# Growing the mixed sums of layer 1 in a PSUM bank, two bases at a time

## The chip, the cores and the metric

The kernel runs on one core of one Trainium2 chip. The metric is device time in microseconds (us). Before the change three runs gave 4489.93 us as their median (4488.4 to 4491.97).

## What is computed

A graph network of two relational convolutions, a linear map by node type, and a mixture-of-experts feed-forward layer, on 6250 nodes with 256 features, 206,250 edges, 8 relations and 8 experts. What matters here is the second convolution and what follows it:

```python
def _rgcn_conv(x, edge_index, edge_type, basis, comp, root, bias):
    W = jnp.einsum('rb,bde->rde', comp, basis)
    h = jnp.einsum('nd,rde->nre', x, W)
    ...
    mean = sums / jnp.maximum(cnt, 1.0)[:, None]
    agg = mean.reshape(n, R, -1).sum(axis=1)
    return agg + x @ root + bias
...
for e in range(E):
    h = jax.nn.gelu(jnp.einsum('bsd,dh->bsh', xn, W1[e]) + b1[e], approximate=False)
    y_e = jnp.einsum('bsh,hd->bsd', h, W2[e]) + b2[e]
    y = y + y_e * w_full[..., e, None]
```

There are 4 basis matrices. Since each relation's weight is a sum of the four with the coefficients `comp`, the kernel first adds up, for each basis b, the eight relations' means times `comp[r, b]`, and only then multiplies by the four bases: 4 products in place of 8. These four sums are the "mixed" sums of this document.

## The kernel before

Nodes are worked on in 49 pairs of blocks, 128 nodes each. Layer 0 runs first for all pairs (to about 2245 us), then layer 1 with everything behind it. In layer 1 the passes of one loop overlap three pairs: while pair y is gathered and summed, pair a = y - 1 goes through transform, root, linear map by type, two layer norms and the router, and pair r = y - 2 through the eight experts. All feature matrices are fp32.

The parts, by engine, in layer 1 (line numbers are those of the kernel before):

- POOL issues the indirect gathers of source rows (L643). TensorE sums them by relation and node into banks 0 and 1 with one-hot matrices (L1477).
- VectorE scales these sums by the inverse counts into `scaled` (L1119), then `mix_bases` forms `mixed`, 32 instructions a pair: one for each relation r and basis b. Those of r = 0 write (TENSOR_SCALAR, L1074), the other 28 multiply and add onto what stands (SCALAR_TENSOR_TENSOR, L1076). Both sides are in SBUF.
- TensorE's `transform` multiplies `mixed` by the bases into columns 0 to 255 of bank T (L1519). VectorE adds the root term (L1154), ACT applies the ReLU (L783), TensorE multiplies by the five type weights (L1549, L1550), VectorE picks by mask (L1167) and does the two layer norms (L1145 to L1150).
- Experts: `up` (L1574) makes the hidden rows, ACT the GELU (L811), `down` (L1587) the outputs, and VectorE adds them, weighted, onto the running output (L1215, one `expert` call each). The outputs of even and odd experts take turns in two banks, so `down(e)` waits on the semaphore `y_acc` until `expert(e - 2)` has been added.

The order on each engine is written out by hand: `dense` on TensorE and on ACT, `body` on VectorE. `body` cuts the 32 mixing instructions into pieces that stand between the other work: 0 to 3 and 4 to 7 around the router's `margin`, 8 to 15 before expert 4, 16 to 23 before expert 5, and 24 to 31 at the end. Expert 5 (and expert 0) is also where VectorE first builds the one-hot matrices of the next pair (L1095, L1097), ahead of its own add.

`Chain.link` puts a semaphore on an instruction and makes the next VectorE instruction wait for it; it is how the kernel orders a write before a read on VectorE itself. Before the change there is a link behind each four mixing instructions (all four bases of one relation), seven a pair.

Of the kernel before, what the change touches and what calls it, by code (L numbers as in the profile page):

```python
# [6 lines left out]
ALU = mybir.AluOpType  # L7
ACT = mybir.ActivationFunctionType
# [6 lines left out]
P = 128  # L15
N, D, E, R, NBASIS, TYPES = 6250, 256, 206250, 8, 4, 5
EXPERTS, HID = 8, 512
EPS = 1e-5
HALVES = D // P
# [20 lines left out]
PARTS = 3  # L40
MROWS = (BLOCKS + 1) * SLOTS
SPARE = BLOCKS * SLOTS + P
MIXES = R * NBASIS
# [27 lines left out]
def build(nc, x, src, dst, etype, ntype, basis0, comp0, root0, bias0, basis1, comp1, root1, bias1,  # L71
          lin_w, lin_b, gamma, beta, Wr, br, W1, b1, W2, b2, out):
    with ExitStack() as ctx:
# [25 lines left out]
        mixed = sb("mixed", [P, NBASIS, HALVES, P], F32)  # L99
        scaled = sb("scaled", [P, 2, HALVES, R, P], F32)  # L100
# [8 lines left out]
        xnext = spare[:, 3 * D:4 * D].rearrange("p (k n) -> p k n", k=HALVES)  # L109
# [9 lines left out]
        ident = sb("ident", [P, P], F32)  # L119
# [18 lines left out]
        zn = sb("zn", [P, D], F32)  # L138
# [12 lines left out]
        wf_parts = sb("wf_parts", [P, PARTS, 32], BF16)  # L151
# [3 lines left out]
        wfT_b = wfT[0:PARTS * 32, 0:P // 2].bitcast(BF16)  # L155
# [81 lines left out]
        T, T2, C = bank[2], bank[3], bank[4]  # L237
        HP = bank[4:6]
        YP = bank[6:8]
        ROOTED = bank[5]  # L240
        LG = T2[:, 384:384 + EXPERTS]


        raw_in = [sem(f"raw_in{i}") for i in range(3)]
# [76 lines left out]
        lg_read = sem("lg_read")  # L321
        wf_done = sem("wf_done")
        wfT_ps = sem("wfT_ps")
        wfT_done = sem("wfT_done")
# [379 lines left out]
        def _(act_):  # L704
            sc = nc.scalar
# [113 lines left out]
            def dense(a=None, r=None):  # L819
                if r is not None:  # L820
                    gelu(r, 0)
                    gelu(r, 1)
                if a is not None:
                    relu(1, a + PAIRS, a)
                if r is not None:
                    gelu(r, 2)
                if a is not None:
                    deviation(a, 0)
                    deviation(a, 1)
                if r is not None:  # L830
                    gelu(r, 3)
                if a is not None:
                    act_.wait_ge(znT_done, START + a + 1)
                    if not isinstance(a, int) or a > 0:
                        act_.wait_ge(lg_done, a)
                    for k in range(HALVES):
                        last = sc.activation(xnext[:, k, :], T2[:, k * P:(k + 1) * P], ACT.Identity,
                                             bias=beta_sb[:, k:k + 1], scale=gamma_sb[:, k:k + 1])
                    last.then_inc(xnext_done, 1)
                if r is not None:  # L840
                    gelu(r, 4)
                if a is not None:
                    act_.wait_ge(margin_done, a + 1)
                    sc.activation(soft[:, 1:2], soft[:, 0:1], ACT.Tanh, scale=0.5).then_inc(tanh_done, 1)
                if r is not None:
                    gelu(r, 5)
                    gelu(r, 6)
                    act_.wait_ge(wfT_ps, r + 1)
                    sc.activation(wfT_b, T2[0:PARTS * 32, 256:256 + P], ACT.Copy).then_inc(wfT_done, 1)
                    gelu(r, 7)  # L850
                if a is not None:
                    act_.wait_ge(xnext_done, a + 1)
                    sc.activation(xnT[:, :, :], xnext[:, :, :], ACT.Copy).then_inc(xnT_done, 1)
# [8 lines left out]
        def _(dve):  # L862
            v = nc.vector
# [201 lines left out]
            def mix_bases(G, first=0, last_=MIXES, at=0):  # L1065

                if first == 0:
                    dve.wait_ge(tr_done, G)
                    dve.wait_ge(sc_ready, G * 2 + (START + 2))
                for j in range(first, last_):  # L1070
                    r, b = divmod(j, NBASIS)
                    s = comp_sb[1][:, r * NBASIS + b:r * NBASIS + b + 1]
                    if r == 0:
                        ins = v.tensor_scalar(mixed[:, b, :, :], scaled[:, at, :, r, :], s, None, ALU.mult)  # L1074
                    else:
                        ins = v.scalar_tensor_tensor(out=mixed[:, b, :, :], in0=scaled[:, at, :, r, :],  # L1076
                                                     scalar=s, in1=mixed[:, b, :, :], op0=ALU.mult, op1=ALU.add)
                    if b == NBASIS - 1 and r < R - 1:
                        ch.link(ins)
                if last_ == MIXES:  # L1080
                    ins.then_inc(mixed_ready, 1)
# [186 lines left out]
            def second_layer():  # L1268

                def body(at, a=None, r=None, y=None, x=None):  # L1270

                    if r is not None:
                        expert(r, 0, x)
                    elif x is not None:
                        plain(1)
                        one_hots(0, x + PAIRS)
                    if a is not None:
                        masks(a)
                        add_root(a)
                    if r is not None:  # L1280
                        expert(r, 1)
                    if a is not None:
                        typed(a)
                    if r is not None:
                        expert(r, 2)
                    if y is not None:
                        scale(1, 1, y + PAIRS, y, at)
                        mix_bases(y + PAIRS, 0, 4, at)
                    if a is not None:
                        margin(a)  # L1290
                    if y is not None:
                        mix_bases(y + PAIRS, 4, 8, at)
                    if r is not None:
                        expert(r, 3)
                    if a is not None:
                        route(a)
                    for e, (first, last_) in ((4, (8, 16)), (5, (16, 24))):
                        if y is not None:
                            mix_bases(y + PAIRS, first, last_, at)
                        if r is not None:  # L1300
                            expert(r, e, x if e == 5 else None)
                    if r is None and x is not None:
                        plain(3)
                        one_hots(1, x + PAIRS)
                    if r is not None:
                        expert(r, 6)
                    if x is not None:
                        scale(1, 0, x + PAIRS, x, 1 - at)
                    if r is not None:
                        add_biases(r)  # L1310
                        expert(r, 7)
                    if a is not None:
                        take_weights(a)
                    if y is not None:
                        mix_bases(y + PAIRS, 24, MIXES, at)

                plain(1)
                one_hots(0, PAIRS)
                plain(3)
                one_hots(1, PAIRS)  # L1320
                scale(1, 0, PAIRS, 0)
                body(0, y=0, x=1)
                body(1, a=0, y=1, x=2)
                base = ch.base + ch.n
                per = 5 + 4 + 4 + (R - 1)
                with dve.Fori(1, PAIRS // 2) as p2:
                    for at in range(2):
                        p = p2 * 2 + at
                        ch.begin(p * per + (base - 2 * per))
                        body(at, a=p - 1, r=p - 2, y=p, x=p + 1)  # L1330
                        assert ch.n == per, ch.n
                ch.begin(base + per * (PAIRS - 3))
                body(0, a=PAIRS - 2, r=PAIRS - 3, y=PAIRS - 1)
                body(1, a=PAIRS - 1, r=PAIRS - 2)
                body(0, r=PAIRS - 1)
# [12 lines left out]
        def _(pe):  # L1348
            t = nc.tensor
# [145 lines left out]
            def transform(layer, G, p):  # L1495
                if layer == 0:
# [12 lines left out]
                    last.then_inc(tr_done, 1)  # L1509
                    return  # L1510
                pe.wait_ge(mixed_ready, p + 1)
                if not isinstance(p, int) or p > 1:
                    pe.wait_ge(b2_added, p)
                for o_ in range(HALVES):
# [38 lines left out]
            def turn_normed(q):  # L1553
                pe.wait_ge(zn_done, q + 1)
                for k in range(HALVES):
                    last = t.transpose(T2[:, k * P:(k + 1) * P], zn[:, k * P:(k + 1) * P], ident[:, :])
                last.then_inc(znT_done, 1)

            def logits(q):
# [32 lines left out]
            def dense(block_of=None, a=None, r=None, y=None, x=None):  # L1592
# [43 lines left out]
                if r is not None:  # L1636
                    pe.wait_ge(wf_done, r + 1)
                    if a is not None:
                        pe.wait_ge(lg_read, a + 1)
                    t.matmul(T2[0:PARTS * 32, 256:256 + P], wf_parts[:, :, :].rearrange("p j c -> p (j c)"),  # L1640
                             ident_b[:, :], start=True, stop=True).then_inc(wfT_ps, 1)
                downs(5, RUN)
                ups(7, RUN)
# [80 lines left out]
```

## Time and profile before

| | |
|---|---|
| median of three runs | 4489.93 us |
| the profiled execution | 4488.59 us |
| its span | 4486.8 us |
| TensorE's granted clock, mean | 0.808 |
| POOL, TensorE, VectorE, ACT busy | 72%, 84%, 57%, 20% |

```profile
## 2 busy tenths in 40 slices
PE   2577777777777777777749999999999999999999
DVE  6544444444444444444347767676776767677674
POOL 1777777777777777777577777777777777777771
PEclk6566666666666666666659999999999999999999
```

Each digit is the busy share of one fortieth of the span. The left half is layer 0: TensorE (PE) waits there and its granted clock is low. The right half is layer 1: PE is busy throughout, at the full clock, and VectorE (DVE) for some seven tenths. Shares of the page cover both halves; what the change touches lies in the right half alone.

### The profile page before, as it was taken

What the parts mean: (1) busy time and instruction counts of PE and PEld (TensorE: products, weight loads), DVE (VectorE), ACT (ScalarE), POOL (GpSimd) and SP (SyncE); (2) the same over time, 40 slices, a digit from 0 to 9 for tenths busy, and PEclk for the clock granted to TensorE, in tenths of its full rate; (3) what the DMA queues carried; (4) which work ended last, traced back from release to release, by engine and by line L of the source; (5) the groups of instructions that cost most, each with busy time, mean ns of one, the idle gap of its engine ahead of it and who ended that gap; (6) DMA issues with size and microseconds to landing.
All of it is one profiled execution on the core that took longest, in us unless ns stands there. A gap on an engine that the chain in (4) does not pass through costs nothing.

```text
span 4486.8 us, 123997 instructions
## 1 busy us (share of the span) xinstructions
PE 3789.1 (84%) x39540; PEld 3353.5 (75%) x39541; DVE 2570.1 (57%) x7050; ACT 884.6 (20%) x2488; POOL 3241.5 (72%) x3388
## 2 busy tenths in 40 slices
PE   2577777777777777777749999999999999999999
PEld 2466666666666666666638999999999999999998
DVE  6544444444444444444347767676776767677674
ACT  5000000000000000000003333333333333333333
POOL 1777777777777777777577777777777777777771
PEclk6566666666666666666659999999999999999999
DMA  7566656565565665665566666666656666666661
GB/s 231 166 195 199 188 169 170 166 171 169 166 170 167 169 170 166 171 168 168 139 173 173 172 173 173 173 175 173 173 172 172 173 172 176 173 172 173 172 173 30
DMA packets 359934, 762.14 MB, mean 170 GB/s; under 512 B 130183, under 2 KB 183148, under 8 KB 359697
## 3 DMA queue, kind: packets, MB, share of 16 engines
q0 software_dynamic: 215360, 663.86, 52.0%
q1 hardware_dynamic: 130421, 81.69, 6.9%
q10 hardware_dynamic: 14112, 16.06, 1.0%
q8 instruction: 24, 0.39, 0.0%
q14 instruction: 17, 0.14, 0.0%
HBM read 725.56 MB, written 35.78 MB: 170 GB/s over the span
## 4 chain that ended last, share of the span: by engine, by line
PE 67%; issue 12%; POOL 9%; DMA 6%; DVE 4%; SPq 0%; ACT 0%; POOLq 0%; DVEq 0%; ACTq 0%
PE bank L1574 16%; PE bank L1587 15%; PE bank L1477 12%; POOL slot L643 9%; PE bank L1507 8%; PE bank L1473 4%; DMA slot<-table,idx 4%; PE bank L1519 4%; PE bank L1549 3%; PE bank L1550 2%; DVE inv L1110 2%; PE bank L1504 1%; DMA off<-off_d 1%; DVE scaled L1119 1%; DMA table<-ffn_w 0%
## 5 line engine op out<-in xcount | busy, mean ns | idle before, releaser
L643 POOL DMA_INDIRECT slot<-table,idx x3354 | 3219.6, 960 | 1070.7 <-issue 970.8
L1477 PE MATMUL bank<-hot,slot 128*128 (+1 forms) x21168 | 1148.5, 203 | 65.6 <-DMA slot<-table,idx 54.6
L1477 PEld LDWEIGHTS bank<-hot,slot 128*128 128x128 bf16 x21168 | 926.9, 105 | 127.7 <-issue 71.8
L1473 PE MATMUL bank<-hot,ones_b 128*128 x1764 | 388.5, 220 | 519.8 <-DMA slot<-table,idx 195.7
L1574 PE MATMUL bank<-root_sb,ffn_w 128*128 128x128 f32 x6272 | 773.9, 278 | 0.0
L1473 PEld LDWEIGHTS bank<-hot,ones_b 128*128 128x128 bf16 x1764 | 180.8, 103 | 779.5 <-issue 761.3
L1587 PE MATMUL bank<-ffn_w,act 128*128 128x256 f32 x3136 | 759.5, 385 | 1.3 <-DVE root_sb L1215 1.0
L1574 PEld LDWEIGHTS bank<-root_sb,ffn_w 128*128 128x128 f32 x6272 | 741.9, 192 | 8.0
L1587 PEld LDWEIGHTS bank<-ffn_w,act 128*128 128x128 f32 x3136 | 564.8, 190 | 63.3 <-issue 1.4
L1109 DVE TENSOR_SCALAR inv<-bank 128x512 f32<-128x512 f32 x98 | 67.7, 691 | 926.4 <-PE bank L1477 846.8
L1076 DVE SCALAR_TENSOR_TENSOR mixed<-scaled,comp_sb,mixed 128x256 f32<-128x256 f32 x1372 | 573.4, 479 | 10.5
L811 ACT ACTIVATE act<-bank,small 128x128 f32<-128x128 f32 x1568 | 445.9, 368 | 591.4 <-PE bank L1574 565.4
L1119 DVE TENSOR_TENSOR scaled<-bank,inv 128x512 f32<-128x512 f32 (+1 forms) x392 | 378.8, 1042 | 90.8 <-PE bank L1477 48.7
L1110 DVE RECIPROCAL inv<-inv 128x512 f32<-128x512 f32 x98 | 328.6, 3353 | 3.3
L1091 DVE TENSOR_SCALAR hot<-iota_b,rel 128x56 bf16<-128x56 bf16 x1872 | 280.9, 256 | 8.5 <-DMA off<-off_d 8.1
L783 ACT ACTIVATE hcur<-bank,small 128x128 f32<-128x128 f32 x98 | 30.6, 363 | 1224.2 <-PE bank L1507 1132.0
L1507 PE MATMUL bank<-scaled,basis_sb 128*128 (+1 forms) x1568 | 256.0, 317 | 0.0
L1507 PEld LDWEIGHTS bank<-scaled,basis_sb 128*128 128x128 f32 x1568 | 241.7, 235 | 0.0
L1215 DVE SCALAR_TENSOR_TENSOR root_sb<-bank,wfull,root_sb 128x256 f32<-128x256 f32 x343 | 165.7, 483 | 99.9 <-PE bank L1587 92.6
L1519 PE MATMUL bank<-mixed,basis_sb 128*128 128x128 f32 x1568 | 188.7, 279 | 0.0
L1519 PEld LDWEIGHTS bank<-mixed,basis_sb 128*128 128x128 f32 x1568 | 180.6, 193 | 0.0
L1167 DVE SCALAR_TENSOR_TENSOR rest<-bank,tmask,rest 128x256 f32<-128x256 f32 x196 | 94.8, 484 | 115.1 <-PE bank L1550 115.1
(178 smaller groups left out, 2874.4 us busy)
## 6 DMA issues: line engine op xcount, KB each, us to landing
slot<-table,idx POOLq DMA_INDIRECT x3354
inv<-inv_d SPq DMA_DIRECT2D x98, 256.0 KB
table<-parts ACTq DMA_DIRECT2D x49, 192.0 KB
ffn_w<-in_L_ffn_W_dram SPq DMA_DIRECT2D x16, 512.0 KB, 6.0
table<-ffn_w SPq DMA_DIRECT2D x6, 1344.0 KB, 7.2
typed_x_d<-zn ACTq DMA_DIRECT2D x49, 128.0 KB
zn<-in_x_dram SPq DMA_DIRECT2D x48, 128.0 KB
root_sb<-typed_x_d SPq DMA_DIRECT2D x48, 128.0 KB
```

The lines of the kernel that those rows point to most:

```text
L643: gp.indirect_dma_start(out=slot[:, k, :], out_offset=None, in_=table[layer], in_offset=bass.IndirectOffsetOnAxis(ap=idx[:, h, k:k + 1], a ...
L811: last = sc.activation(act[:, e % 2, c, :], HP[e % 2][:, c * P:(c + 1) * P], ACT.Gelu, bias=b1_sb[:, e * HCH + c:e * HCH + c + 1])
L1076: ins = v.scalar_tensor_tensor(out=mixed[:, b, :, :], in0=scaled[:, at, :, r, :], scalar=s, in1=mixed[:, b, :, :], op0=ALU.mult, op1=ALU.add)
L1091: last = v.tensor_scalar(hot[:, h, k, :], iota_b[:, :], rel[:, h, k:k + 1], None, ALU.is_equal)
L1110: ch.link(v.reciprocal(iv, iv))
L1119: last = v.tensor_tensor(scaled[:, at, k, :, h * BD:(h + 1) * BD].rearrange("p a r n -> p a n r"), S[k][:, :].rearrange("p (a n r) -> p a ...
L1473: t.matmul(C[:, at], ones_b[:, :], oh, start=(k == 0), stop=(k == TILES - 1), skip_group_check=True)
L1477: last = t.matmul(S[f][:, at], slot[:, k, q * D + f * P:q * D + (f + 1) * P], oh, start=(k == 0 and q == 0), stop=(k == TILES - 1 and q == ...
L1507: last = t.matmul(T[:, cols], relation(r, k, cols), scaled[:, at, k, r, :], start=False, stop=(k == HALVES - 1 and r == R - 1))
L1519: last = t.matmul(T[:, o_ * P:(o_ + 1) * P], basis_sb[:, b, k, o_ * P:(o_ + 1) * P], mixed[:, b, k, :], start=(n == 1), stop=(n == NBASIS ...
L1574: last = t.matmul(HP[e % 2][:, c * P:(c + 1) * P], w1_sb[:, e, k, c * P:(c + 1) * P], xnT[:, k, :], start=(k == 0), stop=(k == HALVES - 1))
L1587: last = t.matmul(YP[e % 2][:, 0:D], act[:, e % 2, c, :], w2_sb[:, e, c, :], start=(c == 0), stop=(c == HCH - 1))
```

## The change

Bank T2 (bank 3) becomes the place where the mixed sums grow. It holds 512 fp32 columns, so two bases of 256 columns fit, and the order of the 32 instructions is turned: first bases 0 and 1 over all eight relations, then bases 2 and 3. Relations 0 to 6 write to and read from the bank; relation 7 reads the bank and writes the finished sum to `mixed` in SBUF. Since every second instruction now reads what the one two before it wrote, there is a link behind every second instruction: 15 a pair instead of 7. The link that counted 7 counts 2 * 8 - 1 = 15.

What stood in T2 in layer 1 moves to the columns 256 to 511 of T: the turned rows before the router, the logits (last eight columns) and the turned routing weights. `transform`, which writes T, gets a wait that the previous pair's logits have been read.

```diff
-        LG = T2[:, 384:384 + EXPERTS]
+        TURNED = T[:, D:2 * D]
+        LG = T[:, 2 * D - EXPERTS:2 * D]
+
+        def grown(b):
+
+            return T2[:, b % 2 * D:(b % 2 + 1) * D].rearrange("p (k n) -> p k n", k=HALVES)
...
                 for j in range(first, last_):
-                    r, b = divmod(j, NBASIS)
+                    r, b = j % (2 * R) // 2, j // (2 * R) * 2 + j % 2
                     s = comp_sb[1][:, r * NBASIS + b:r * NBASIS + b + 1]
+                    acc = grown(b)
+                    to = acc if r < R - 1 else mixed[:, b, :, :]
                     if r == 0:
-                        ins = v.tensor_scalar(mixed[:, b, :, :], scaled[:, at, :, r, :], s, None, ALU.mult)
+                        ins = v.tensor_scalar(to, scaled[:, at, :, r, :], s, None, ALU.mult)
                     else:
-                        ins = v.scalar_tensor_tensor(out=mixed[:, b, :, :], in0=scaled[:, at, :, r, :],
-                                                     scalar=s, in1=mixed[:, b, :, :], op0=ALU.mult, op1=ALU.add)
-                    if b == NBASIS - 1 and r < R - 1:
+                        ins = v.scalar_tensor_tensor(out=to, in0=scaled[:, at, :, r, :],
+                                                     scalar=s, in1=acc, op0=ALU.mult, op1=ALU.add)
+                    if j % 2 == 1 and j < MIXES - 1:
                         ch.link(ins)
...
-                per = 5 + 4 + 4 + (R - 1)
+                per = 5 + 4 + 4 + (2 * R - 1)
...
                 pe.wait_ge(mixed_ready, p + 1)
+                if not isinstance(p, int) or p > 0:
+                    pe.wait_ge(lg_read, p)
...
-                    last = t.transpose(T2[:, k * P:(k + 1) * P], zn[:, k * P:(k + 1) * P], ident[:, :])
+                    last = t.transpose(TURNED[:, k * P:(k + 1) * P], zn[:, k * P:(k + 1) * P], ident[:, :])
```

The other hunks replace T2 by TURNED where ACT reads the turned rows and weights, and where TensorE writes the turned weights.

The order on VectorE (DVE), inside the loop over pairs, from the first mixing piece to the router. Before: (`comp_sb` is the coefficient, REGISTER_ALU of L68 is a link's wait, `lg` the router's logits)

```order
368 L1119 TENSOR_TENSOR scaled<-bank,inv 128x64x8 x2
369 L1074 TENSOR_SCALAR mixed<-scaled,comp_sb 128x256 x4
370 L68 REGISTER_ALU
371 L1176 TENSOR_TENSOR lg<-bank,br_sb 128x8
```

And now:

```order
377 L1126 TENSOR_TENSOR scaled<-bank,inv 128x64x8 x2
378 L1081 TENSOR_SCALAR bank<-scaled,comp_sb 128x256 x2
379 L68 REGISTER_ALU
380 L1083 SCALAR_TENSOR_TENSOR bank<-scaled,comp_sb,bank 128x256 x2
381 L68 REGISTER_ALU
382 L1183 TENSOR_TENSOR lg<-bank,br_sb 128x8
```

Four first writes became two first writes, a link and two adds. The other two first writes moved to the piece before expert 5. That piece before, from expert 4's add to expert 5's (`hot` is the one-hot matrix; the second `root_sb` row is expert 5):

```order
394 L1215 SCALAR_TENSOR_TENSOR root_sb<-bank,wfull,root_sb 128x256
395 L1217 REGISTER_ALU
396 L1076 SCALAR_TENSOR_TENSOR mixed<-scaled,comp_sb,mixed 128x256 x4
397 L68 REGISTER_ALU
398 L1076 SCALAR_TENSOR_TENSOR mixed<-scaled,comp_sb,mixed 128x256 x4
399 L68 REGISTER_ALU
400 L870 MEMSET idle 128x1
...
407 L1097 TENSOR_TENSOR hot<-iota_b,bank 128x1008
408 L1086 UNCONDITIONAL_BRANCH
409 L1215 SCALAR_TENSOR_TENSOR root_sb<-bank,wfull,root_sb 128x256
```

And now:

```order
411 L1222 SCALAR_TENSOR_TENSOR root_sb<-bank,wfull,root_sb 128x256
412 L1224 REGISTER_ALU
413 L1081 TENSOR_SCALAR bank<-scaled,comp_sb 128x256 x2
414 L68 REGISTER_ALU
415 L1083 SCALAR_TENSOR_TENSOR bank<-scaled,comp_sb,bank 128x256 x2
416 L68 REGISTER_ALU
417 L1083 SCALAR_TENSOR_TENSOR bank<-scaled,comp_sb,bank 128x256 x2
418 L68 REGISTER_ALU
419 L1083 SCALAR_TENSOR_TENSOR bank<-scaled,comp_sb,bank 128x256 x2
420 L68 REGISTER_ALU
421 L875 MEMSET idle 128x1
...
430 L1222 SCALAR_TENSOR_TENSOR root_sb<-bank,wfull,root_sb 128x256
```

Eight mixing instructions with two links became eight with four, all of them ahead of expert 5's add. No other instruction of any engine changes its place.

## Rows read from the trace of the kernel before

**Rows 1.** Busy time by stretch: layer 0, layer 1, one pass, a disturbed pass, the end.
```profile
core 0: us, PE busy (x) PEld busy (x) DVE busy (x) ACT busy (x) POOL busy (x), PEclk, DMA share, GB/s
1000.00:2000.00 1000.00, 760.30 (x7839) 629.87 (x7837) 437.51 (x1148) 33.40 (x94) 756.79 (x799) 0.64 0.60 169
...
3000.00:3043.55 43.55, 43.55 (x470) 40.61 (x469) 31.48 (x89) 15.48 (x45) 33.15 (x34) 1.00 0.61 173
3741.37:3786.31 44.94, 44.24 (x470) 40.97 (x469) 31.64 (x89) 15.65 (x45) 34.28 (x36) 1.00 0.60 172
4398.00:4437.00 39.00, 37.95 (x260) 35.04 (x259) 26.99 (x81) 15.68 (x45) 0.00 (x0) 1.00 0.02 5
```

**Rows 2.** Waits in 2400 to 4380 us, PE, then DVE: total, times, longest.
```profile
PE bank L1477 <- DMA slot<-table,idx: 0.9, 3, 0.4
...
DVE hcur L1154 <- PE bank L1519: 175.0, 45, 4.7
DVE root_sb L1215 <- PE bank L1587: 59.7, 85, 1.2
```

**Rows 3.** DVE in time, one pass: start, length, idle before. Router's rows left out.
```profile
2956.77 0.48 DVE L1215 SCALAR_TENSOR_TENSOR root_sb<-bank,wfull,root_sb 128x256 f32<-128x256 f32 x1 [0.19 <-PE bank L1587]
2959.51 1.33 DVE L1074 TENSOR_SCALAR mixed<-scaled,comp_sb 128x256 f32<-128x256 f32 x4
2960.91 0.17 DVE L1176 TENSOR_TENSOR lg<-bank,br_sb 128x8 f32<-128x8 f32 x1
2961.74 1.67 DVE L1076 SCALAR_TENSOR_TENSOR mixed<-scaled,comp_sb,mixed 128x256 f32<-128x256 f32 x4
2963.44 0.48 DVE L1215 SCALAR_TENSOR_TENSOR root_sb<-bank,wfull,root_sb 128x256 f32<-128x256 f32 x1
2964.77 3.38 DVE L1076 SCALAR_TENSOR_TENSOR mixed<-scaled,comp_sb,mixed 128x256 f32<-128x256 f32 x8
2968.71 3.38 DVE L1076 SCALAR_TENSOR_TENSOR mixed<-scaled,comp_sb,mixed 128x256 f32<-128x256 f32 x8
2972.76 1.20 DVE L1097 TENSOR_TENSOR hot<-iota_b,bank 128x1008 bf16<-128x1008 bf16 x1
2973.88 0.48 DVE L1215 SCALAR_TENSOR_TENSOR root_sb<-bank,wfull,root_sb 128x256 f32<-128x256 f32 x1
2979.05 3.38 DVE L1076 SCALAR_TENSOR_TENSOR mixed<-scaled,comp_sb,mixed 128x256 f32<-128x256 f32 x8
```

**Rows 4.** PE's weight loads (PEld) in time, around down(7) of that pass.
```profile
2973.89 0.73 PEld L1477 LDWEIGHTS bank<-hot,slot 128*128 128x128 bf16 x18
2974.55 1.59 PEld L1587 LDWEIGHTS bank<-ffn_w,act 128*128 128x128 f32 x8
```

**Rows 5.** A pass without slack: DVE's write at 2346.71, the weight load that waited.
```profile
2346.71 0.41 DVE L1150 TENSOR_SCALAR zn<-zn,mv,rstd 128x256 f32<-128x256 f32 x1
2347.17 0.20 PEld L1556 LDWEIGHTS bank<-ident,zn 128*128 128x128 f32 x2 [3.61 <-DVE zn L1150]
```

**Rows 6.** Two mixing instructions of DVE: no link between them; with a link.
```profile
3009.08 0.88 DVE L1076 SCALAR_TENSOR_TENSOR mixed<-scaled,comp_sb,mixed 128x256 f32<-128x256 f32 x2
...
3009.47 1.00 DVE L1076 SCALAR_TENSOR_TENSOR mixed<-scaled,comp_sb,mixed 128x256 f32<-128x256 f32 x2
```

**Rows 7.** DVE's groups by form: shapes, count, busy us, mean ns.
```profile
L1109 DVE TENSOR_SCALAR inv<-bank 128x512 f32<-128x512 f32 x98 | 67.7, 691 | 926.4 <-PE bank L1477 846.8 <-issue 79.6
...
L1057 DVE TENSOR_SCALAR basis_sb<-linw_sb,small 128x512 f32<-128x512 f32 x4 | 1.7, 483 | 0.0
...
L1154 DVE TENSOR_TENSOR hcur<-bank,featT 128x256 f32<-128x256 f32 x49 | 20.8, 424 | 197.8 <-PE bank L1519 197.8
L1221 DVE TENSOR_TENSOR root_sb<-root_sb,bank 128x256 f32<-128x256 f32 x49 | 19.9, 406 | 0.1
...
L1097 DVE TENSOR_TENSOR hot<-iota_b,bank 128x1008 bf16<-128x1008 bf16 x92 | 110.7, 1204 | 3.2
```

**Rows 8.** PE's transform in the first pass and in a later one.
```profile
2330.94 5.59 PE L1519 MATMUL bank<-mixed,basis_sb 128*128 128x128 f32 x32
...
2985.03 3.82 PE L1519 MATMUL bank<-mixed,basis_sb 128*128 128x128 f32 x32
```

More of the change, by code:

```diff
@@ L836, in dense @@
                     for k in range(HALVES):
-                        last = sc.activation(xnext[:, k, :], T2[:, k * P:(k + 1) * P], ACT.Identity,
+                        last = sc.activation(xnext[:, k, :], TURNED[:, k * P:(k + 1) * P], ACT.Identity,
                                              bias=beta_sb[:, k:k + 1], scale=gamma_sb[:, k:k + 1])
@@ L848, in dense @@
                     act_.wait_ge(wfT_ps, r + 1)
-                    sc.activation(wfT_b, T2[0:PARTS * 32, 256:256 + P], ACT.Copy).then_inc(wfT_done, 1)
+                    sc.activation(wfT_b, TURNED[0:PARTS * 32, 0:P], ACT.Copy).then_inc(wfT_done, 1)
                     gelu(r, 7)
@@ L1639, in dense @@
                         pe.wait_ge(lg_read, a + 1)
-                    t.matmul(T2[0:PARTS * 32, 256:256 + P], wf_parts[:, :, :].rearrange("p j c -> p (j c)"),
+                    t.matmul(TURNED[0:PARTS * 32, 0:P], wf_parts[:, :, :].rearrange("p j c -> p (j c)"),
                              ident_b[:, :], start=True, stop=True).then_inc(wfT_ps, 1)
```

## The prediction

> **What bounds the kernel now.** First the busy times by stretch [rows 1]. In layer 0 TensorE is busy 760 of 1000 us at a granted clock of 0.64. The change leaves layer 0 alone, so its time stands. In layer 1 a pass over one pair takes 43.55 us, and TensorE's busy time in it is 43.55 us at a granted clock of 1.00, while VectorE is busy 31.48 us and POOL 33.15. By this TensorE is the bound of layer 1, and a VectorE edit could cost or give nothing.
>
> Second the waits of 2400 to 4380 us, which are 45 such passes [rows 2]. TensorE's matmuls wait 0.9 us in all for gathers and nowhere for VectorE. VectorE waits for TensorE: 3.9 us a pass at the root add (175.0 over 45), and 0.7 us for expert outputs, some two a pass. So nothing that makes VectorE quicker can gain more than about a microsecond; the question is where VectorE, if slower, is late.
>
> Third the order in time of one pass [rows 3, 4]. VectorE last waits for TensorE ahead of expert 2's add, at 2956.77 (0.19 us). From there it works through without waiting for matmuls: scaling, mixing instructions 0 to 23 in pieces of 4, 4, 8 and 8, the router, one one-hot build, and expert 5's add at 2973.88. That add ends at 2974.36, and `down(7)` on TensorE needs it (`y_acc`): its first weight load stands at 2974.55. That is 0.19 us behind, after 17.59 us of VectorE work. Is that slack? A weight load that had really been waiting, for a write that ended at 2346.71 + 0.41 = 2347.12, began at 2347.17 [rows 5], so 0.05 is the signal's own way, and 0.14 us is left. TensorE is thus fully busy but with VectorE on its heels once a pass. This is the place that decides. The last piece (24 to 31) has room: it ends at 2979.05 + 3.38 = 2982.43, and the transform that reads its sums starts at 2985.03 [rows 3, 8], 2.60 us later.
>
> **The change part by part.**
>
> *Links.* Without a link the second mixing instruction starts 0.88 - 0.48 = 0.40 us after the first; with one, 1.00 - 0.48 = 0.52 [rows 6]. A link costs 0.12 us, because it takes the overlap of two instructions away. Four instructions with one link took 3 * 0.40 + 0.52 = 1.72 (the piece 4 to 7 and its tail: 2961.74 to 2963.44, 1.70 [rows 3]); with two links they take 1.84. Of the eight links added to a pair, six stand in instructions 0 to 23: 6 * 0.12 = 0.72 us ahead of expert 5. The other two stand behind it and meet the root add's 3.9 us of waiting [rows 2] or the room ahead of the transform.
>
> Here a rule of the Trainium skill speaks against me. "VectorE: DVE Perf Modes", section "The DRAIN you can't avoid", says that copies with a semaphore behind each took as long as copies with one behind the last, so that a semaphore costs nothing extra. By it the 0.72 would be 0. The trace does not agree for these instructions: 0.52 against 0.40 [rows 6].
>
> *First writes.* The four of r = 0 take 2959.51 to 2960.91 = 1.40 us, tail included, against 1.70 for four adds [rows 3]; a single-source instruction with both sides in SBUF goes fast: 512 columns in 483 ns, against 691 for one that reads a bank [rows 7]. Into a bank I expect the slow rate, so a first write costs what an add costs, 0.40 to the next. The first piece then takes 1.70 + about 0.04 of tail: +0.34. The two first writes that are now instructions 16 and 17 stand in for adds, at the same price: 0. If they kept their old speed, the first piece would grow by half of the 0.34 only (two adds in place of two first writes) and instructions 16 and 17 would win the other half back: then this term is 0.
>
> *Adds with the running sum in a bank.* No row shows an instruction that reads and writes a bank at this size. Nearest are: expert's add, one side from a bank, 0.48 [rows 3], the same as the mixing add in SBUF; the one-hot build with one side in a bank, 1204 ns, after whose start the next instruction begins 1.12 us later (2972.76 to 2973.88), an overlap of 0.08 as between adds in SBUF [rows 3, 7]; and two plain adds, 424 ns with the bank as first side and 406 as second [rows 7]. I take 0, as the adds of the same kind show. The lower end is those 0.02 less for each of 24: -0.4 us. The upper end is an instruction whose write to a bank lets nothing overlap: 12 unlinked starts at 0.48 instead of 0.40, +1.0 us.
>
> The Trainium skill, same page, section "The TRN2 errata", gives an instruction from PSUM 120 cycles of fixed cost against 58 from SBUF. At 0.96 GHz that is an estimated 0.065 us an instruction, and 24 of them would add 1.5 us a pass; the equal durations of reads above [rows 3, 7] do not bear it out, and for writes no row speaks.
>
> *Moved buffers and the new wait.* The turned rows, logits and weights keep their instructions and change only their columns: 0. The wait for `lg_read` of the previous pair at the transform names an event of the router (about 2961), and the sums of that pass are finished at 2982.43 behind it on the same engine; it is never last: 0. What would be queued behind it is the whole of TensorE.
>
> *Sum.* Ahead of expert 5: 0.72 + 0.34 = 1.06 us more. Slack 0.14 (in the pass of rows 6, 0.05 more; I take 0.15). TensorE then stands 0.91 us in every pass that has both an expert 5 and a one-hot build ahead of it. The build stands in 92 places, two a pass, so there are 46 such passes [rows 7]. After a stall both engines shift together: expert 2's add still waits for TensorE, so the next pass loses the same again. 46 * 0.91 = 42 us. In the last passes the one-hot build (1.20 us, rows 3) is gone ahead of expert 5 and the slack returns; in the first passes TensorE waits for gathers. The profiled execution took 4488.59 us: 4488.6 + 42 = 4530.6. The runs' median is 1.3 us above that execution, so 4532 us.
>
> By the two ends of the unknown terms: with cheap first writes and cheap bank adds, 1.06 - 0.34 - 0.4 = 0.32, less 0.15, gives 8 us and 4498; with no overlap in a bank, 2.06 - 0.15 = 1.91 a pass, 88 us and 4578.
>
> **The rivals.**
>
> *Bank adds are so much cheaper that VectorE is on time (not slower).* If reading and writing the sum in PSUM takes 0.91 / 24 = 0.04 us or more off each of the 24 starts, expert 5 comes no later than now, TensorE goes through, and the time is 4488 to 4491; at best the 0.9 us of gather waits also goes, and a few late passes (44.94 instead of 43.55, rows 1). The point from which it decides is a mean distance of 0.42 us between starts, links included, in place of 0.46. For it: the 406 ns row. Against it: half of what is needed, and expert's add shows none of it. Chance 0.15, with 0.02 in it for a gain over 0.2%.
>
> *No overlap in a bank.* Starts at 0.48 apart even where there is no link: 4578. For it: no row shows what follows a write of this size to a bank. Against: reads from one overlap as usual. Chance 0.12, and 0.03 for still dearer.
>
> *Links are free,* by the rule above: only the first writes count, 0.34 - 0.15 = 0.19 a pass, 9 us, 4499. Against it stands the row that measures a link. Chance 0.04.
>
> *The granted clock falls.* If short stalls brought TensorE back to the lower of its levels (layer 0's rows), a transform would take 5.59 us as in the first pass, not 3.82 [rows 8], and layer 1 would grow by hundreds of us. Against it: the pass of 3741 to 3786 has 0.7 us without a matmul, and the one of 4398 to 4437 has 1.05, both at 1.00 [rows 1]. Chance 0.01.
>
> *TensorE hides it:* the wait of `down(7)` is not as tight as I read it, since its weight load may sit in a queue with more room than 0.14. Each tenth of a microsecond is 5 us. This is inside the main case, which goes from 4498 to 4550.
>
> **How the numbers follow.** Main case 0.65, at 4532. Two measurements of this kernel can tell apart about 0.2%, 9 us. Slower by over 0.2%: 0.65 + 0.15 + 0.01, and most of the free links less the low end of the main case, 0.80. Within: 0.18. Faster: 0.02. The range takes in the main case and the end without overlap, and on the lower side reaches to the case that VectorE is on time: 4489 to 4578. The main case's own range is 4498 to 4550.
>
> **What the profile would show.** Right: passes of some 44.5 us; a row of `down(7)`'s matmuls (L1587 before) waiting for VectorE's expert add, some 46 times 0.9 us; expert 5's add 18.6 us behind expert 2's start instead of 17.59; mixing adds of 0.48 us, 0.40 or 0.52 apart; the granted clock of layer 1 still 1.00. Wrong: passes of 43.55 us with no such wait, which would mean cheaper bank adds if their rows are below 0.44, or free links if pairs stand 0.40 apart. First writes of 0.35 us in a bank would put down that term alone.

## The result: 0.9% slower, where it was forecast

The changed kernel takes 4529.49 us (median of four runs, 4528.26 to 4530.71), beside 4490.95 for the kernel before: a ratio of 1.0088, with an interval of 1.0075 to 1.0101. The forecast was 4532. Its profiled execution has a span of 4527.6 us, 40.8 more than before.

The waits of the changed kernel in 2400 to 4380 us, those of [rows 2]: engine and line, who was waited for, total, times, longest. (The change adds lines: L1222 is expert's add, L1596 is `down`, L1083 the mixing adds, L648 the gathers.)

```profile
DVE hcur L1161 <- PE bank L1528: 165.7, 44, 3.9
...
POOL slot L648 <- PE bank L1484: 122.1, 183, 2.3
...
DVE root_sb L1222 <- PE bank L1596: 58.8, 85, 1.2
...
PE bank L1596 <- DVE root_sb L1222: 35.5, 45, 1.0
```

The last row, of which [rows 2] have nothing, is new. TensorE's `down` waits for VectorE's expert add 45 times in this stretch, once a pass, 35.5 us in all. The waits for gathers that stood in [rows 2] are gone. The order in time shows which add it is. VectorE, in one pass (start, length, idle before; router rows left out):

```profile
3013.93 0.48 DVE L1222 SCALAR_TENSOR_TENSOR root_sb<-bank,wfull,root_sb 128x256 f32<-128x256 f32 x1 [0.19 <-PE bank L1596]
3016.71 0.88 DVE L1081 TENSOR_SCALAR bank<-scaled,comp_sb 128x256 f32<-128x256 f32 x2
3017.62 0.88 DVE L1083 SCALAR_TENSOR_TENSOR bank<-scaled,comp_sb,bank 128x256 f32<-128x256 f32 x2
3018.53 0.17 DVE L1183 TENSOR_TENSOR lg<-bank,br_sb 128x8 f32<-128x8 f32 x1
...
3019.36 1.79 DVE L1083 SCALAR_TENSOR_TENSOR bank<-scaled,comp_sb,bank 128x256 f32<-128x256 f32 x4
3021.19 0.48 DVE L1222 SCALAR_TENSOR_TENSOR root_sb<-bank,wfull,root_sb 128x256 f32<-128x256 f32 x1
...
3032.06 0.48 DVE L1222 SCALAR_TENSOR_TENSOR root_sb<-bank,wfull,root_sb 128x256 f32<-128x256 f32 x1
```

And TensorE's weight loads behind it:

```profile
3031.06 0.73 PEld L1484 LDWEIGHTS bank<-hot,slot 128*128 128x128 bf16 x18
3032.65 1.38 PEld L1596 LDWEIGHTS bank<-ffn_w,act 128*128 128x128 f32 x7 [0.87 <-issue]
```

Expert 2's add still starts 0.19 us behind TensorE, as in [rows 3]; expert 5's add ends at 3032.54, which is 18.61 us later instead of 17.59. The weight load of `down(7)` follows 0.11 us behind it, after 0.87 us in which TensorE loaded nothing. The first piece takes 1.82 us (3016.71 to 3018.53) against 1.40, the second 1.83 (3019.36 to 3021.19) against 1.70 [rows 3].

The stretch as a whole, and one pass of it (columns as in [rows 1]):

```profile
2400.00:4380.00 1980.00, 1944.50 (x20843) 1809.88 (x20842) 1456.39 (x3916) 687.94 (x1955) 1445.88 (x1527) 1.00 0.60 170
3013.93:3058.43 44.50, 43.72 (x470) 40.69 (x469) 32.73 (x89) 15.50 (x45) 32.20 (x34) 1.00 0.61 169
```

A pass is 44.50 us instead of 43.55, TensorE is idle 0.78 of it, and its granted clock is still 1.00. (The pass grew by 0.95; the profile models the ends of matmuls, so what it shows as idle need not be all of the delay.) The 46 starts of expert 2's add in the loop, first and last:

```profile
2390.66 0.48 DVE L1222 SCALAR_TENSOR_TENSOR root_sb<-bank,wfull,root_sb 128x256 f32<-128x256 f32 x1
...
4393.53 0.48 DVE L1222 SCALAR_TENSOR_TENSOR root_sb<-bank,wfull,root_sb 128x256 f32<-128x256 f32 x1 [0.19 <-PE bank L1596]
```

(4393.53 - 2390.66) / 45 = 44.51 us, and each single step lies between 44.45 and 44.73, so all passes are alike. Before, the same 45 steps ran from 2389.87 to 4353.78, 43.64 on the mean: 43.55 in most, and four longer ones, 3.8 us in all. In the longest, the 44.94 of [rows 1], TensorE waits 0.4 us for a gather.

### The profile page after: what moved, and what is told of

The parts are those of the page before. It is cut to its first block, busy times and chain, and to the rows that moved or that the text cites. A ratio compares the mean times of both kernels' runs of the same rounds, so it can differ in the third digit from the quotient of the medians.

```text
span 4527.6 us, 124365 instructions
## 1 busy us (share of the span) xinstructions
PE 3800.9 (84%) x39540; PEld 3358.7 (74%) x39541; DVE 2625.9 (58%) x7050; ACT 884.7 (20%) x2488; POOL 3204.2 (71%) x3388
## 4 chain that ended last, share of the span: by engine, by line
PE 69%; issue 11%; POOL 8%; DVE 6%; DMA 5%; ACT 0%; SPq 0%; POOLq 0%; DVEq 0%; ACTq 0%
PE bank L1583 16%; PE bank L1596 15%; PE bank L1484 13%; PE bank L1514 9%; POOL slot L648 8%; PE bank L1480 5%; DMA slot<-table,idx 4%; PE bank L1528 4%; PE bank L1558 3%; PE bank L1559 2%; DVE inv L1117 2%; PE bank L1511 2%; DVE scaled L1126 1%; DVE root_sb L1222 1%; DVE inv L1116 0%
## 5 line engine op out<-in xcount | busy, mean ns | idle before, releaser
L648 POOL DMA_INDIRECT slot<-table,idx x3354 | 3182.2, 949 | 1141.1 <-issue 947.5
L1596 PE MATMUL bank<-ffn_w,act 128*128 128x256 f32 x3136 | 758.8, 385 | 38.5 <-DVE root_sb L1222 38.2
L1596 PEld LDWEIGHTS bank<-ffn_w,act 128*128 128x128 f32 x3136 | 564.7, 190 | 104.0 <-issue 42.5
L1083 DVE SCALAR_TENSOR_TENSOR bank<-scaled,comp_sb,bank 128x256 f32<-128x256 f32 x1176 | 517.4, 486 | 19.2
L1222 DVE SCALAR_TENSOR_TENSOR root_sb<-bank,wfull,root_sb 128x256 f32<-128x256 f32 x343 | 165.6, 483 | 99.6 <-PE bank L1596 92.9
```

Of the source, the lines that this page charges most:

```text
L648: gp.indirect_dma_start(out=slot[:, k, :], out_offset=None, in_=table[layer], in_offset=bass.IndirectOffsetOnAxis(ap=idx[:, h, k:k + 1], a ...
L1083: ins = v.scalar_tensor_tensor(out=to, in0=scaled[:, at, :, r, :], scalar=s, in1=acc, op0=ALU.mult, op1=ALU.add)
L1596: last = t.matmul(YP[e % 2][:, 0:D], act[:, e % 2, c, :], w2_sb[:, e, c, :], start=(c == 0), stop=(c == HCH - 1))
```

## The experiments

The theory: what slows the kernel is the time that VectorE needs from expert 2's start to expert 5's end (the segment, below), added to by links and by slow first writes; the bank itself is neutral. The main rival: it is reading and writing the bank. Segments and lags in the texts below are means over the 46 passes of a profiled execution.

**Links alone, in SBUF.** The kernel before with this edit (and the count of links):

```diff
-                    if b == NBASIS - 1 and r < R - 1:
+                    if j % 2 == 1 and j < MIXES - 1:
                         ch.link(ins)
```

> The kernel before (sums in SBUF, old order) with a link behind every second mixing instruction, 15 a pair instead of 7. Theory (links take the overlap away and expert 5's add comes late for down(7)): six added links ahead of expert 5 at 0.12 us, 0.72 us more from expert 2's start to expert 5's end (17.58 to about 18.3); with a slack of about 0.08 (the weight load's lag falls from 0.195 to 0.116) a stall of 0.64 a pass, 46 passes, about 29 us: 4515 to 4522. Rival (it is reading and writing the bank that costs): 4490. Rival (a semaphore between instructions costs nothing): 4490.

It was run twice. The first time the profiled execution took 4512.9 us, and three timed ones 4528.5 to 4531.7; the kernel before lay at 4497.5 beside it (ratio 1.0072). The second time, on another chip:

> The kernel before with 15 links once more (e1_links). Its profiled run was 4513 and its timed runs 4528 on a chip on which the kernel before also ran 8 us slow. If that was the chip's: timed and profiled agree here at 4513 to 4520, as 46 passes of 44.17 us give. If it belongs to the kernel: the gap of 15 us comes back.

There it took 4514.63 (4512.27 to 4518.06), at the lower edge of the 4515 to 4522 first expected, ratio 1.0049, 1.0033 to 1.0064, and the gap did not come back. The segment is 18.25 us both times, 0.67 more than the 17.59 of before. VectorE's first two pieces (first run):

```profile
3011.69 1.27 DVE L1074 TENSOR_SCALAR mixed<-scaled,comp_sb 128x256 f32<-128x256 f32 x4
...
3013.89 1.79 DVE L1076 SCALAR_TENSOR_TENSOR mixed<-scaled,comp_sb,mixed 128x256 f32<-128x256 f32 x4
3015.72 0.48 DVE L1215 SCALAR_TENSOR_TENSOR root_sb<-bank,wfull,root_sb 128x256 f32<-128x256 f32 x1
```

Four adds with two links take 1.83 us (3013.89 to 3015.72), what the same four take in the bank, and 1.70 with one link [rows 3]. The link in the first piece costs next to nothing here: from its start to `lg` the piece takes 1.41 us on the mean of the passes, 1.40 without it. The 0.67 thus comes from the five links between adds. TensorE's waits in the second run:

```profile
PE bank L1587 <- DVE root_sb L1215: 18.9, 45, 0.5
```

So the links alone, with not one byte in the bank, bring back the wait of `down` and about 24 us of the 38.5. The rival that the bank is all that costs falls, and so does the one that a semaphore is free here.

**The changed order, in SBUF.** As above, and the order of the changed kernel:

```diff
-                    r, b = divmod(j, NBASIS)
+                    r, b = j % (2 * R) // 2, j // (2 * R) * 2 + j % 2
```

> The changed order (bases 0 and 1 over all relations, then 2 and 3) and its 15 links, but the sums grow in SBUF, in the mixed buffer, and the banks are those of before. Theory: links 0.72, and the first writes at their old fast rate lose two places in the first piece and win them back in the piece before expert 5: 0.72 in all, time as with the links alone, 4515 to 4522; the rest up to the changed kernel (some 10 us) is the slow rate of first writes into a bank. Rival (bank accesses carry the cost): 4490.

Its segment is 18.18 us, passes 44.09, the profiled execution 4509.3. Its timed runs (4523.1 to 4528.6, ratio 1.0065) were taken on the same chip as the first run of the links alone and share its gap, so only the profile is used. The order as such costs nothing: it is a little under the links alone. That a first write into SBUF stays fast shows in the segment, too: 0.42 under the changed kernel's.

**Half in the bank, old order, 7 links.** The changed kernel with

```diff
-                    r, b = j % (2 * R) // 2, j // (2 * R) * 2 + j % 2
+                    r, b = divmod(j, NBASIS)
...
-                    acc = grown(b)
+                    acc = grown(b) if b < 2 else mixed[:, b, :, :]
...
-                    if j % 2 == 1 and j < MIXES - 1:
+                    if b == NBASIS - 1 and r < R - 1:
```

> The changed kernel's banks, but bases 0 and 1 grow in the bank and bases 2 and 3 in SBUF, relation by relation as before, 7 links. Theory: adds in the bank cost the same as in SBUF; only two first writes a pair go at the slow rate, +0.2 us less 0.08 slack, 0.1 a pass: 4493 to 4497. Rival (the bank is what costs, 1.0 us over 24 instructions): half of it, 0.5 less 0.08, 4508 to 4512. Rival (bank adds are cheaper): 4490 and rows under 0.47.

It took 4496.1 beside 4497.51, ratio 0.9997 (0.9988 to 1.0007): no change that can be told. The 18 to 22 us over the kernel before that the rival asked for do not come. This kernel holds every form side by side. Its instructions by form: shortest, median and longest length in ns.

```profile
L1081 DVE TENSOR_SCALAR bank<-scaled,comp_sb x90: 477/483/489, 2434.8 to 4354.8; 128x256 f32<-128x256 f32 x90
L1081 DVE TENSOR_SCALAR mixed<-scaled,comp_sb x90: 333/346/547, 2435.6 to 4355.4; 128x256 f32<-128x256 f32 x90
...
L1083 DVE SCALAR_TENSOR_TENSOR mixed<-scaled,comp_sb,mixed x638: 472/480/514, 2401.2 to 4377.0; 128x256 f32<-128x256 f32 x160
L1083 DVE SCALAR_TENSOR_TENSOR bank<-scaled,comp_sb,bank x546: 470/484/592, 2400.5 to 4374.5; 128x256 f32<-128x256 f32 x182
```

An add in the bank takes 484 ns, in SBUF 480. A first write takes 483 in the bank and 346 in SBUF. Its segment is 17.66 us, 0.07 over before and less than the 0.2 expected; its first piece takes 1.49 us on the mean, against 1.40 before and 1.82 with all first writes in the bank. Why two slow first writes cost so little beside two fast ones, no run shows.

**First writes at an add's price, in SBUF.** The kernel before, its four first writes as two-source instructions; the sums come out different.

```diff
-                        ins = v.tensor_scalar(mixed[:, b, :, :], scaled[:, at, :, r, :], s, None, ALU.mult)
+                        ins = v.scalar_tensor_tensor(out=mixed[:, b, :, :], in0=scaled[:, at, :, r, :],
+                                                     scalar=s, in1=scaled[:, at, :, r, :], op0=ALU.mult, op1=ALU.add)
```

> The kernel before with its four first writes as two-source instructions, in SBUF: scaled times coefficient plus scaled in place of scaled times coefficient, so the values of the sums differ. Main theory: a first write at an add's price, 0.34 us more ahead of expert 5 less 0.08 slack, 0.26 a pass, 12 us: 4499 to 4502 in the profiled run. Theory A (only the single-source first writes vary): timed runs equal the profiled one. If it is any instruction with two sources in SBUF that varies, the timed runs stay 8 us or more above.

It took 4495.04 beside 4490.75, ratio 1.0011 (1.0001 to 1.002): smaller than expected (its profiled execution took 4498.4). The segment grew by 0.30 (17.88), the lag at `down(7)` fell to 0.115 and the pass rose to 43.78. Since 0.30 more of segment gave 0.23 more of pass, the slack was 0.07. The gap between profiled and timed runs that the first run of the links had shown is not here, and not in the kernel before beside it.

**Both costs, without the bank.** The last edit on top of the links alone.

> Both costs of the change without the bank: 15 links (every second instruction) and the four first writes as two-source instructions, sums in SBUF; values differ as in f3_first. If the bank itself is neutral, expert 2's start to expert 5's end is 18.6 us as in the changed kernel, passes take 44.5 us and the time is 4525 to 4531. If the bank costs or gives something, this kernel is off the changed one by 46 times that.

It took 4535.05 (4534.36 to 4535.84), ratio 1.0099, above the 4525 to 4531 expected. Segment 18.65, pass 44.55, against 18.61 and 44.51 of the changed kernel. Expert 5's wait, in one pass:

```profile
3034.67 1.53 PE L1588 MATMUL bank<-ffn_w,act 128*128 128x256 f32 x6 [0.81 <-DVE root_sb L1216]
```

With links and slow first writes in SBUF the kernel is as slow as the changed one, and 5 us slower still. So the bank as such costs nothing. The changed kernel itself was run beside this one:

> The changed kernel once more, beside the kernel before. In the last call the timed runs of kernels whose first writes (single-source, both sides in SBUF) stand ahead of expert 5 came 8 to 18 us above their profiled run, while e4_moved did not. Theory A (those first writes wait on something that differs between runs, 0.2 to 0.35 us a pass, and a kernel on the edge at expert 5 passes it on): the changed kernel has none of them in SBUF, so its timed runs equal its profiled one within 2 us, about 4529. Theory B (the chip or the runs as such are slower): timed runs 8 to 18 us above the profiled one here too.

It took 4529.76 (4528.65 to 4530.7), ratio 1.0087, its profiled execution 4528.65. Timed runs lie within 2.1 us of the profiled one. Of the 5.7 us between the two profiled executions of this pair, the 45 steps hold only 1.7; 2.1 lie ahead of the first mixing instruction of layer 1, where the two kernels do not differ. What the bank gives can't be read from this pair.

**Four instructions moved behind expert 5.** The changed kernel with

```diff
-                    for e, (first, last_) in ((4, (8, 16)), (5, (16, 24))):
+                    for e, (first, last_) in ((4, (8, 16)), (5, (16, 20))):
...
-                        mix_bases(y + PAIRS, 24, MIXES, at)
+                        mix_bases(y + PAIRS, 20, MIXES, at)
```

> The changed kernel with mixing instructions 20 to 23 moved from ahead of expert 5's add to the last piece, which becomes 20 to 31. Theory: 1.83 us less ahead of expert 5, so the slack is back (lag of the weight load 0.2 or more, no stall); the last piece ends some 1.4 us ahead of the transform. Passes of 43.55 us, time 4488 to 4492. If the sums' bank, its links or the shared bank T cost anything anywhere else than at expert 5, the time stays above that.

> The changed kernel with instructions 20 to 23 behind expert 5 (e4_moved) once more, beside the kernel before and the SBUF kernel with the same move. Theory C (sums in the bank leave POOL's gathers 22 ns shorter, 950 in place of 972, and the few passes that gathers make late are gone): 4484 to 4488, 3 to 6 us under the kernel before, and POOL's mean at 950 again. Rival (the 0.25% of the earlier call was that chip's): level with the kernel before within 2 us.

It took 4486.65 beside 4497.51 (ratio 0.9975, 0.9966 to 0.9985) and, on another chip, 4485.16 beside 4491.02 (0.9986, 0.9977 to 0.9995). It is faster than both kernels. Expert 5's and expert 6's adds, and the weight load of `down(7)`, in the second run:

```profile
3016.66 0.48 DVE L1222 SCALAR_TENSOR_TENSOR root_sb<-bank,wfull,root_sb 128x256 f32<-128x256 f32 x1
3017.97 0.48 DVE L1222 SCALAR_TENSOR_TENSOR root_sb<-bank,wfull,root_sb 128x256 f32<-128x256 f32 x1 [0.83 <-PE bank L1596]
...
3018.14 0.95 PEld L1596 LDWEIGHTS bank<-ffn_w,act 128*128 128x128 f32 x5
```

Expert 5 ends at 3017.14, 1.00 us ahead of the weight load, and VectorE now waits for TensorE again at expert 6. So nothing that the change does elsewhere (the shared bank T, the new wait, the other links) costs time that shows. The same stretch as above:

```profile
2400.00:4380.00 1980.00, 1980.00 (x21304) 1848.31 (x21303) 1480.92 (x4000) 703.42 (x1999) 1477.81 (x1560) 1.00 0.61 174
```

TensorE is busy 1980.00 of 1980.00 us: nothing makes it wait there.

**The same move in SBUF.** The kernel before with the move of four instructions.

> The kernel before (sums in SBUF, old order, 7 links) with mixing instructions 20 to 23 moved behind expert 5's add. Theory A: 1.7 us of room ahead of expert 5 absorbs whatever the first writes lose, so timed runs equal the profiled one, 4484 to 4489, 0.2% under the kernel before where that one's timed runs are high. Theory B: the timed runs lie 8 us above the profiled one. For the main reading: passes of 43.55 us and a lag at down(7) of about 1.8 us.

> The kernel before with the same move, sums in SBUF (f2_before_moved) on the same chip as g1_moved. Theory C: POOL's mean 972 to 974, late passes as in the kernel before, time within 3 us of it and 3 to 8 us above g1_moved. Theory A (only lateness at expert 5 differs between runs): equal to g1_moved.

It took 4492.5 beside 4490.75 (ratio 1.0002, 0.9993 to 1.0012), where 4484 to 4489 had been expected, and 4492.89 beside 4491.02 (1.0004, 0.9995 to 1.0013), on the chip on which the moved kernel with the bank took 4485.16. The lag at `down(7)` is 1.95 us in the second run, so expert 5 is not late; yet TensorE waits for gathers:

```profile
PE bank L1477 <- DMA slot<-table,idx: 1.4, 3, 0.6
PE bank L1477 <- issue: 1.1, 4, 0.4
```

Seven of its passes are late by over 0.3 us, 5.9 us in all (eight and 7.9 us in the first run), and none of the moved kernel with the bank. POOL's gather instructions in 2400 to 4380 us, shortest, median and longest in ns. Kernel before:

```profile
L643 POOL DMA_INDIRECT slot<-table,idx x1551: 946/947/1257, 2400.2 to 4378.9; - x194
```

The changed kernel:

```profile
L648 POOL DMA_INDIRECT slot<-table,idx x1527: 944/946/966, 2399.6 to 4378.8; - x191
```

Links and two-source first writes in SBUF:

```profile
L643 POOL DMA_INDIRECT slot<-table,idx x1527: 944/947/1228, 2399.5 to 4380.0; - x191
```

The median is the same, but in the SBUF kernels some gathers are held for up to 0.3 us: 284 of the 1551 of the kernel before take over 1000 ns, and none of the changed kernel. The mean falls from 972 to 947 ns, for 34 a pass. (In the moved kernels with the bank 11 and 2 of 1560 take over 1000 ns, the longest 1084.) The third row has no single-source first write at all. In order of time the held gathers lie beside the mixing adds, here in the kernel before:

```profile
2964.53 0.95 POOL L643 DMA_INDIRECT slot<-table,idx  x1 [0.30 <-issue]
2964.77 3.38 DVE L1076 SCALAR_TENSOR_TENSOR mixed<-scaled,comp_sb,mixed 128x256 f32<-128x256 f32 x8
2965.78 1.08 POOL L643 DMA_INDIRECT slot<-table,idx  x1 [0.30 <-PE bank L1477]
2967.17 1.01 POOL L643 DMA_INDIRECT slot<-table,idx  x1 [0.30 <-issue]
2968.18 0.48 DVE L1215 SCALAR_TENSOR_TENSOR root_sb<-bank,wfull,root_sb 128x256 f32<-128x256 f32 x1
2968.49 0.95 POOL L643 DMA_INDIRECT slot<-table,idx  x1 [0.30 <-issue]
```

So it is the two-source adds with both tensors in SBUF that hold POOL. The Trainium skill, "SBUF — State Buffer", section "Who interferes with whom", says that a VectorE instruction with two inputs in SBUF contends with a GpSimd instruction that reads SBUF, because its second input comes through a read interface that the two share. These rows agree with it: a gather reads its row numbers (`idx`) from SBUF, and it is longer beside adds with two inputs there. That the held gathers are what makes the passes late is inferred. The half kernel sets a limit to it: the mean of its gathers is 966 ns, and it has no late pass.

Theory A of the expectations (that only lateness at expert 5 differs between runs) falls with this pair: with 1.95 us of lag the SBUF kernel is still 7.7 us above the one with the bank. In the profiled executions 6.5 of 8.8 us lie in the 45 steps.

What stays open: on one chip the timed runs of the kernels with sums in SBUF lay 8 us (before), 11 (half), 16 and 19 us (links, pairs) above their profiled executions, and the one with sums in the bank and slack at expert 5 did not (4486.65 and 4486.26). On the two other chips there was no such gap. Held instructions would fit it, but no profile of such a longer execution exists, and none of these runs shows it.

## Why the prediction was right, point by point

- *What bounds the kernel, and where it decides.* Right: the one weight load with VectorE on its heels was that of `down(7)`, and it is there that TensorE now waits, 45 times in the stretch. Passes went to 44.50, forecast "some 44.5".
- *Links, 0.72 us ahead of expert 5.* Measured 0.67 (18.25 - 17.59). Right in mechanism, 8% too large: the five links between adds cost 0.13 each, the one between fast first writes 0.01. The Trainium skill's rule ("VectorE: DVE Perf Modes", "The DRAIN you can't avoid") that a semaphore costs nothing extra does not hold for these overlapping instructions.
- *First writes at an add's price.* Right: 483 ns in the bank against 346 in SBUF. The term was 0.34; as two-source instructions in SBUF the four gave 0.30 alone and 0.39 on top of the links, and in the bank 0.42 on top of links and order (18.61 - 18.18). The fast form is uneven (333 to 547 ns), so one pass is a poor measure of it.
- *Adds in the bank, 0.* Right: 484 against 480 ns, and unlinked starts 0.40 apart (0.88 - 0.48) with no loss of overlap. The two ends of that term fall. The 1.5 us a pass that the prediction estimated from the Trainium skill's "The TRN2 errata" ("VectorE: DVE Perf Modes") do not appear either.
- *The sum, 1.06.* Measured 1.02 (18.61 - 17.59).
- *The slack, 0.15.* This step missed. It was 0.06 to 0.08 (segment grown less pass grown; or 0.19 less 0.115): the lag of before is 0.19 [rows 3, 4] in that pass, and where `down(7)` waits it is 0.115, not the 0.05 that [rows 5] gave for a transpose. The row was of another kind of wait: `down` waits for two semaphores, `y_acc` by an instruction of its own ahead of the load. That this makes the difference was not tested. The two misses point in opposite ways: 1.02 - 0.07 = 0.95 a pass, against 0.91.
- *46 passes, the last ones free.* Missed by one. The pass without a one-hot build already waited for VectorE before the change, and waits longer now, by 0.87 us. TensorE's row of it, in the kernel before:

```profile
4414.12 1.10 PE L1587 MATMUL bank<-ffn_w,act 128*128 128x256 f32 x4 [1.04 <-DVE root_sb L1215]
```

  And in the changed kernel:

```profile
4454.95 0.89 PE L1596 MATMUL bank<-ffn_w,act 128*128 128x256 f32 x3 [1.91 <-DVE root_sb L1222]
```

- *What was not in the sum.* The 45 steps took 43.1 us more than 45 passes of 43.55, but only 39.0 more than before's own (2002.87 against 1963.91), since its late passes (3.8 us) are gone. With 0.8 ahead of the steps, 0.9 in the pass of the last rows and 0.2 elsewhere behind them, that makes the 40.8 of the span. The prediction had these late passes only in its rival, as a gain of at best 0.9 us plus "a few late passes", and left the freed POOL out of the argument.
- *Luck in the number.* The mechanism held, but that 4532 lies within 3 us of 4529.49 is in part luck: a slack too large, a sum slightly too large, a missed last pass and the vanished late passes cancel in part. The 0.8 us ahead of the steps is not the change's, either: between profiled executions of kernels that are alike up to there, the first mixing instruction of layer 1 starts anywhere from 2300.3 to 2306.6 us.
- *The new wait and the moved buffers, 0.* Right: with the four instructions moved, TensorE is busy throughout. *The clock.* Right, 1.00.

## What to carry to other kernels

A fully busy engine can still be one step from waiting: look in each pass for the semaphore that is set last before it is needed, and count what an edit adds ahead of that one point. Here 1.0 us more on an engine that is 72% busy in a pass cost 0.95 us a pass, and moving four instructions behind that point gave all of it back and left the change 0.14% ahead (0.25% on the chip with the unexplained gap). Read the least lag from a wait of the same kind at the same place, not from any wait.

## What the runs showed of the hardware

- Two overlapping VectorE instructions of 256 fp32 columns start 0.40 us apart; a semaphore between them makes it 0.52. The same holds in SBUF and in PSUM (a bank).
- A single-source multiply of 256 fp32 columns takes 346 ns from SBUF to SBUF and 483 from SBUF to PSUM; a two-source one 480 and 484.
- VectorE's adds with two tensors in SBUF hold POOL's indirect gathers for up to 0.3 us (1257 ns against a median of 947). With the running sum in PSUM the longest is 966 (1084 with four instructions moved), and the mean falls from 972 to 947. The late passes of the kernels before, as it is and with the move (4 to 8 us of a run), do not occur there.
